# Softmax attention kernel: SyncE's order of maxima rows and stacks, GpSimd's transfers spread over the steps, extra matmuls on other steps

## Chip, cores, metric

One core of a Trainium2 chip runs the whole program in one launch. The metric is the device time of one execution in microseconds (us); lower is better.

## What is computed

The reference is a two-layer block on x of shape (8, 512, 128): a layer norm, softmax attention with 16 heads of width 8, a gate from a mixture of experts, then a second attention and a second gate. The change touches only the program's first part. That part computes the softmax attention, and on the side it sorts the tokens by expert and lays the experts' weights out in HBM for the next part:

```python
q = split_heads(_binlinear(x, Wq, bq)); k = ...; v = ...
att = jnp.einsum('bhtd,bhsd->bhts', q, k) * scale
att = jax.nn.softmax(att, axis=-1)
y = jnp.einsum('bhts,bhsd->bhtd', att, v)
return _binlinear(y, Wp, bp)
...
scores = jax.nn.softmax(x @ gate_w, axis=-1)
topk_w, topk_idx = jax.lax.top_k(scores, K)
```

## The kernel before

The program has three parts, one after the other: `attention0` (the part in question), `moe` and `second_layer`. Each engine has its own instruction list, written out by hand, and engines wait for each other on semaphores.

**Steps.** `attention0` has 8 batches of 4 quads of 4 key tiles: 128 steps, numbered s, with batch b = s // 16 and t = s % 16. In a step TensorE (PE) does four score matmuls (`score`, L480), four matmuls that recompute scores for the row maxima of the step that is eight ahead (`maxima`, L463), and the weighting of values for the step before (`weigh`, L492; it leaves 16 matmul records a step in the profile). ScalarE (ACT) does the four exponentials (L643), VectorE (DVE) two reductions for the maxima (L763). Scores go through three PSUM banks in turn, maxima through two slots, so PE can be ahead of ACT and DVE by those buffers only.

**Maxima.** When a quad's four tiles are reduced, PE turns the maxima (`turn`, L470, at t = 0, 4, 8, 12), DVE splits them in a high and a low part (L773, L775), and SyncE (SP) writes them by eight small DMAs as rows of `q_stack` (`max_rows`, L291). The quad's first score waits for those rows; there are four steps between the turn and that score.

**Extras.** Some steps hold more: `gather` of the finished batch (L507, t = 1, 2), `q_k` of the batch after next (L431, t = 3, 5), `turn_y` (L516, t = 4), `project` (L524, t = 6), `values` of the next batch (L438, t = 9). At step 21 `count` begins the sort by expert.

**Stacks.** After `q_k`, ACT copies the result and GpSimd (POOL) splits it (`split_one`, L365, L367). SP writes the parts to HBM (`spread`, L273, six DMAs of 256 KB) and loads them back in another layout (`stack`, L283, two DMAs of 1 MB). The maxima of a batch's first tile wait for its stack; they run at t = 8 of the batch before. SP's list for each b from -1 is: `max_rows(4b+2)`, `spread(b+2)`, `max_rows(4b+3)`, `stack(b+2)`, `max_rows(4b+4)`, `max_rows(4b+5)`. SP works through it in order, and stops at each wait.

**POOL's transfers.** Before the first step POOL issues one 5.2 MB transfer that pads `sorted_rows` (L387) and four that pack the experts' weights (L390, L392, 3 MB in all). Then it goes on to the splits. Behind the splits of batches 4, 5, 6 and 7 it issues 16 indirect transfers each (`sort_rows`, L399): each scatters 128 rows of 520 bytes from SBUF to `sorted_rows` in HBM. Nothing holds these 64 back but the splits ahead of them and the places they need, so sixteen go out one behind the other.

Of the kernel before, what the change touches and what calls it, by code (L numbers as in the profile page):

```python
# [16 lines left out]
P = 128  # L17
C = 128
B, T = 8, 512
TT = T // P  # L20
NT = B * TT
# [13 lines left out]
EXPERTS, DFF = 8, 256  # L35
CHUNKS = DFF // P
EPS_L1 = 1e-12
TOPK = 2
# [109 lines left out]
def attention0(nc, io, S):  # L148

    scale = DH ** -0.5  # L150
    with ExitStack() as ctx:
# [70 lines left out]
        WRITES = 16 * 2 * len(HALVES)  # L222
        ROWS = 16 * 2 * GH

        COUNT_AT = 21
        units = []
        for s in range(-AHEAD, LAST):
            if s + AHEAD < LAST:
                units.append(("max", s + AHEAD, 0))
            if s + AHEAD < LAST:  # L230
                units.append(("max", s + AHEAD, 1))
            if s >= 16 and s % 16 in (1, 2):
                units.append(("gather", s // 16 - 1, s % 16 - 1))
            if s >= 16 and s % 16 == 6:
# [9 lines left out]
        for s in range(LAST):  # L244
            b, t = s // 16, s % 16
            cols += [("s", s, j) for j in range(GH)]
            if t == 4 and b >= 1:
                cols.append(("y", b - 1, 0))
            if t in (3, 5) and b + 2 < B:
                cols.append(("qk", b + 2, t // 2 - 1))  # L250
            if t == 9 and b + 1 < B:
# [15 lines left out]
        def _(sp):  # L267
# [90 lines left out]
        @block.gpsimd  # L358
        def _(pool):
            def split_one(b, op, done):  # L360
                f, pt = full[op], parts[op]
                wait(pool, col_free, col_no["qk", b, op] + 1)
                if b >= 1:
                    wait(pool, written, WRITES * b)
                pool.tensor_copy(pt[:, 0, :], f[:, :]).then_inc(high, 1)  # L365
                wait(pool, high, 2 * b + op + 1)
                pool.tensor_tensor(pt[:, 1, :], f[:, :], pt[:, 0, :], ALU.subtract).then_inc(done, 1)  # L367

            pool.memset(yn[:, :, :], 1.0).then_inc(ones_set, 1)
            pool.wait_ge(small, 16 * 5)  # L370
            for op in range(2):
                pool.tensor_copy(laid[:, op, :].rearrange("o (d c r) -> o r c d", d=DH, c=NG),
                                 biases[:, op, :].rearrange("o (r c d) -> o r c d", r=GH, c=NG)).then_inc(laid_out, 1)
            for i in range(2):
                pool.memset(va[i][:, :, :, :].bitcast(U32), 0).then_inc(zeroed, 1)
                pool.memset(nmax[i][:, :], 0.0)
                pool.memset(before[i][:, 0:HALF, :], 0.0)
                pool.wait_ge(zeroed, i + 1)
                pool.memset(va[i][:, :, 0::2, DH:DH + 1], 1.0)
                pool.memset(va[i][:, :, 1::2, 2 * DH + 1:2 * DH + 2], 1.0).then_inc(filled, 1)  # L380
                if i == 0:
# [7 lines left out]
            for n, name in enumerate(("w_gate", "w_up")):  # L389
                pool.dma_start(S["packed"][:, :, DFF * n:DFF * (n + 1)], io["L0_ffn_" + name]).then_inc(packed, 16)  # L390
            for k in range(CHUNKS):
                pool.dma_start(S["packed"][:, :, 2 * DFF + k * C:2 * DFF + (k + 1) * C],  # L392
                               io["L0_ffn_w_down"][:, k * P:(k + 1) * P, :]).then_inc(packed, 16)

            def number_rows(k):
                return pool.iota(S["rows"][:, :, IDCOL].bitcast(I32), [[T, B], [1, TT]], base=TOKENS * k, channel_multiplier=TT)

            def sort_rows(k, t, done):
                pool.indirect_dma_start(S["sorted"], bass.IndirectOffsetOnAxis(ap=slot[k][:, t:t + 1], axis=0),  # L399
                                        S["rows"][:, t, :], None).then_inc(done, 16)  # L400

            number_rows(0).then_inc(second_set, 1)
            for b in range(2, B):
                split_one(b, 0, split_q)
                split_one(b, 1, split_k)
                if b == 4:
                    pool.wait_ge(scaled, B)
                    pool.wait_ge(padded, 16)
                    pool.wait_ge(second_set, 1)
                    pool.wait_ge(placed, 2)  # L410
                if b in (4, 5):
                    for t in range(HALF * (b - 4), HALF * (b - 3)):
                        sort_rows(0, t, first_in)
                if b == 6:
                    pool.wait_ge(first_in, 16 * NT)
                    number_rows(1).then_inc(second_set, 1)
                    pool.tensor_copy(S["rows"][:, :, WCOL], second_w[:, :]).then_inc(second_set, 1)
                    pool.wait_ge(second_set, 3)
                    pool.wait_ge(placed, 3)
                if b in (6, 7):  # L420
                    for t in range(HALF * (b - 6), HALF * (b - 5)):
                        sort_rows(1, t, second_in)
            pool.wait_ge(packed, 16 * 4)
            pool.wait_ge(second_in, 16 * NT)

        @block.tensor
        def _(pe):
# [153 lines left out]
            for s in range(LAST):  # L581
                b, t = s // 16, s % 16
                score(s, 0)
                score(s, 1)
                if s + AHEAD < LAST:
                    maxima(s + AHEAD, 0)
                if s >= 1:
                    weigh(s - 1, 0)
                score(s, 2)
                score(s, 3)  # L590
                if s + AHEAD < LAST:
                    maxima(s + AHEAD, 1)
                if t in (1, 2) and b >= 1:
                    gather(b - 1, t - 1)
                if t == 4 and b >= 1:
                    turn_y(b - 1)
                if t in (3, 5) and b + 2 < B:
                    q_k(b + 2, t // 2 - 1)
                if t == 6 and b >= 1:
                    project(b - 1)  # L600
                if s == COUNT_AT:
                    count()
                if t == 9 and b + 1 < B:
# [13 lines left out]
        def _(act):  # L617
# [80 lines left out]
            for s in range(LAST):  # L698
                b, t = s // 16, s % 16
                exps(s)  # L700
                if t == 0 and b >= 1:
                    read_o(b - 1, 1)
                if t == 8:
                    read_o(b, 0)
                if t == 4 and b >= 1:
                    read_y(b - 1)
                if t in (3, 5) and b + 2 < B:
                    read_qk(b + 2, t // 2 - 1)
                if t == 9 and b + 1 < B:
                    read_v(b + 1)  # L710
            read_o(B - 1, 1)
            read_y(B - 1)
# [2 lines left out]
        def _(dve):  # L715
# [237 lines left out]
            for s in range(LAST):  # L953
# [5 lines left out]
                if t in (1, 2) and b >= 1:  # L959
                    divide(b - 1, t - 1)  # L960
                if t == 6 and b >= 1:
                    read_s(b - 1)
                if s == COUNT_AT:
                    counted()
# [966 lines left out]
```

## Time and profile before

| what | value |
|---|---|
| median of 3 runs | 1136.46 us (1131.37 to 1138.95) |
| profiled execution, its own time | 1136.64 us |
| its span, from first to last instruction | 1134.8 us |
| mean granted TensorE clock | 0.883 |
| PE, DVE, ACT busy, share of the span | 84%, 62%, 55% |
| first score matmul of the steps, end of the part | 83.8 us, about 545 us |

Times in the rows are us from the span's start. A row of the timeline is an instruction (or some alike, xN), its start and duration, and in brackets how long its engine was idle ahead of it and what released it. "remote" as releaser means that the semaphore moved long after every instruction that raises it had ended by the profile. The clock is a share of full speed: 1.00 is 2.4 GHz, 0.50 is 1.2 GHz. A stretch by windows names its ends, its length, the busy time of each engine with the number of instruction records, the granted clock, and the DMA engines' share and rate.

### The profile page before, as it was taken

Reading aid. Unit: us, or ns where it says so; the run is one execution under the profiler, and the core shown is the slowest. Engines: PE = TensorE matmul, PEld = TensorE weight load, DVE = VectorE, ACT = ScalarE, POOL = GpSimd, SP = SyncE. Lnnn points to the kernel's source line nnn. Section 1 sums busy time; section 2 is a strip of 40 time slices with the busy share of each in tenths; the row PEclk is TensorE's granted clock in tenths of the full one; section 3 lists DMA queues with packets and bytes.
Section 4 is the critical chain, followed back from the end, with each engine's and each line's share of the span. In section 5 each row is a group of like instructions: output and inputs, shape, how many; then the busy total and the mean of one; then the engine's idle time right before and its main releaser. Section 6 shows DMA issues by size and latency. Waiting matters only on the chain. (4 is left out here: it accounts for less than half of the span.)

```text
span 1134.8 us, 18528 instructions
## 1 busy us (share of the span) xinstructions
PE 949.3 (84%) x6760; PEld 493.8 (44%) x6760; DVE 703.7 (62%) x1074; ACT 627.0 (55%) x1354; POOL 343.1 (30%) x329
## 2 busy tenths in 40 slices
PE   3839999959595976999798988859866999999997
PEld 2713344414242432444587877744222344443443
DVE  5547889947393855994133333864775676677654
ACT  2206667736373755788322222226645777787775
POOL 3301010152406051000055552024553455556300
PEclk9557799958597886999899999959977999999999
DMA  5491212121212222000366665212987699999910
GB/s 193 156 364 45 91 58 77 66 105 39 77 57 94 77 81 90 3 3 8 107 197 197 195 204 160 87 28 56 134 133 96 76 102 118 98 108 105 105 20 19
DMA packets 80607, 114.32 MB, mean 101 GB/s; under 512 B 12834, under 2 KB 57892, under 8 KB 77828
## 3 DMA queue, kind: packets, MB, share of 16 engines
q1 hardware_dynamic: 74228, 95.27, 41.1%
q0 software_dynamic: 6288, 17.86, 4.5%
q8 instruction: 54, 0.88, 0.4%
q14 instruction: 37, 0.30, 0.1%
HBM read 56.00 MB, written 33.57 MB: 79 GB/s over the span
## 5 line engine op out<-in xcount | busy, mean ns | idle before, releaser
L763 DVE TENSOR_REDUCE a_nmax<-quad 128x2 f32<-128x1024 f32 x256 | 303.9, 1220 | 121.9 <-PE quad L463 64.4
L643 ACT ACTIVATE a_probs<-bank 128x512 f32<-128x512 f32 x339 | 191.8, 598 | 103.4 <-PE bank L480 40.3
L1654 ACT ACTIVATE a_late<-quad 128x256 f32<-128x256 f32 (+3 forms) x512 | 180.4, 462 | 44.6 <-PE quad L1443 39.6
L492 PE MATMUL av<-a_probs,a_va 128*32 128x256 f32 x2048 | 179.2, 425 | 5.7 <-ACT a_osb L650 3.2
L480 PE MATMUL bank<-q_stack,k_stack 26*128 26x512 f32 x339 | 147.5, 538 | 26.9 <-ACT a_probs L643 19.6
L1792 DVE SCALAR_TENSOR_TENSOR a_late<-a_late,const 128x512 f32<-128x512 f32 x128 | 116.5, 918 | 74.1 <-ACT a_late L1654 73.7
L463 PE MATMUL quad<-k_stack,q_stack 24*128 24x512 f32 x512 | 142.5, 555 | 15.7 <-DVE a_nmax L763 11.2
L643 ACT ACTIVATE a_probs<-misc 128x512 f32<-128x512 f32 x173 | 103.4, 598 | 79.3 <-PE bank L480 61.5
L1078 POOL DMA_INDIRECT expert_rows<-m_ob,m_xr x78 | 74.6, 957 | 187.2 <-DVE m_ob L1177 167.7
L480 PE MATMUL misc<-q_stack,k_stack 26*128 26x512 f32 x173 | 93.4, 540 | 28.6 <-issue 15.9
L1443 PE MATMUL quad<-q_stack,k_stack 96*128 96x256 bf16 (+3 forms) x512 | 103.9, 304 | 7.6 <-ACT a_late L1654 3.8
L1454 PE MATMUL av<-a_late,a_va 128*32 128x512 f32 (+3 forms) x1024 | 97.0, 452 | 9.4 <-DVE a_late L1792 8.9
L480 PEld LDWEIGHTS bank<-q_stack,k_stack 26*128 26x128 f32 x339 | 57.2, 196 | 106.0 <-issue 53.2
L365 POOL CAST a_parts<-a_full 128x512 fp32r<-128x512 f32 x16 | 9.7, 609 | 284.7 <-ACT a_full L625 284.7
L1170 DVE TENSOR_TENSOR m_hid<-m_act,quad 128x512 f32<-128x512 f32 x55 | 37.2, 684 | 81.6 <-PE quad L1106 39.6
L1443 PEld LDWEIGHTS quad<-q_stack,k_stack 96*128 96x128 bf16 x512 | 44.4, 98 | 86.7 <-ACT a_late L1654 63.3
L492 PEld LDWEIGHTS av<-a_probs,a_va 128*32 128x32 f32 x2048 | 42.0, 112 | 80.2 <-issue 55.7
L1374 POOL TENSOR_TENSOR a_rest<-a_full,a_parts 128x512 f32<-128x512 f32 x32 | 42.3, 1321 | 102.7 <-DVE a_parts L1784 102.0
L399 POOL DMA_INDIRECT sorted_rows<-x_rows,a_slot x64 | 62.0, 968 | 32.9 <-issue 18.3
L463 PEld LDWEIGHTS quad<-k_stack,q_stack 24*128 24x128 f32 x512 | 52.5, 202 | 29.6 <-DVE a_nmax L763 24.9
L480 PEld LDWEIGHTS misc<-q_stack,k_stack 26*128 26x128 f32 x173 | 33.9, 196 | 66.8 <-issue 35.2
L1143 ACT ACTIVATE m_act<-bank 128x512 f32<-128x512 f32 x55 | 32.8, 596 | 53.2 <-PE bank L1101 41.4
(255 smaller groups left out, 1412.2 us busy)
## 6 DMA issues: line engine op xcount, KB each, us to landing
m_wu<-packed_weights SPq DMA_DIRECT2D x39, 384.0 KB
spread<-a_parts SPq DMA_DIRECT2D x48, 256.0 KB
q_stack<-a_parts SPq DMA_DIRECT2D x96, 128.0 KB, 7.6
k_stack<-a_parts SPq DMA_DIRECT2D x96, 128.0 KB, 7.8
q_stack<-spread SPq DMA_DIRECT2D x8, 1024.0 KB, 5.1
k_stack<-spread SPq DMA_DIRECT2D x8, 1024.0 KB, 7.3
sorted_rows<-in_shape_constants POOLq DMA_DIRECT2D x1, 5200.0 KB, 22.8
m_xr<-sorted_rows SPq DMA_DIRECT2D x39, 130.0 KB, 2.9
```

The lines of the kernel that those rows point to most:

```text
L399: pool.indirect_dma_start(S["sorted"], bass.IndirectOffsetOnAxis(ap=slot[k][:, t:t + 1], axis=0), S["rows"][:, t, :], None).then_inc(done, 16)
L463: last = pe.matmul(row_slot(n)[:, k, :], qs[b % 4][at, c, qt * P:(qt + 1) * P].bitcast(F32R), ks[b % 4][at, c, :].bitcast(F32R), start=Tru ...
L480: pe.matmul(col_bank(n)[:, :], ks[b % 4][at, c, kt * P:(kt + 1) * P].bitcast(F32R), qs[b % 4][at, c, :].bitcast(F32R), start=True, stop=Tr ...
L492: last = pe.matmul(av[STRIP * j:STRIP * (j + 1), at], va[b % 2][:, kt, GH * j + c, :], probs[:, (GH * s + j) % 8, at], start=(kt == 0 and ...
L643: act.activation(probs[:, (GH * s + j) % 8, :], col_bank(n)[:, :], ACT.Exp, scale=scale).then_inc(col_free, 1)
L763: dve.tensor_reduce(nmax[quad % 2][:, at:at + 2 * TT:TT], row_slot(n)[:, :, :], AX_X, ALU.max, negate=True)\
L1078: pool.indirect_dma_start(S["outcome"], bass.IndirectOffsetOnAxis(ap=to, axis=0), ob[u % NX][:, k, :], None).then_inc(returned[u % NX], 16)
L1374: pool.tensor_tensor(r[:, :], f[:, :], pt[:, 0, :], ALU.subtract).then_inc(rested, 1)
L1443: pe.matmul(quad[:, n % 4, kt * P:T], ks[par][:, h, kt * P:(kt + 1) * P], qs[par][:, h, kt * P:T], start=True, stop=True).then_inc(s_mm, 1)
L1454: last = pe.matmul(av[STRIP * j:STRIP * (j + 1), kt * P:T], va[par][:, kt, GH * g + j, :], probs[:, (64 * b + 4 * t + j) % 12, kt * P:T], ...
L1654: act.activation(probs[:, (64 * b + n) % 12, kt * P:T], quad[:, n % 4, kt * P:T], ACT.Square, bias=1.0, scale=0.25)\
L1792: dve.scalar_tensor_tensor(out=blocks, in0=blocks, scalar=1.0, in1=S["tri"][:, None, :].broadcast_to([P, GH, P]), op0=ALU.add, op1=ALU.mul ...
```

## The change

The extras get steps of their own by a table: `gather` at t = 1 and 3, `turn_y` at 5, `project` at 7, `q_k` at 9 and 11, `values` at 13, `count` at step 22. On SP `spread(b+2)` moves behind `max_rows(4b+4)` and `stack(b+2)` behind `max_rows(4b+5)`. On POOL the padding becomes five transfers of 1.04 MB at steps 4, 10, 14, 18, 24, the packing one each at steps 28, 33, 38, 43, and the sorting one each at steps 48 to 111; each waits until PE has done the weighting of two steps before its own step.

```diff
-        COUNT_AT = 21
+        GATHER_AT, TURN_AT, PROJECT_AT, QK_AT, VALUES_AT, COUNT_AT = (1, 3), 5, 7, (9, 11), 13, 22
...
                         max_rows(NG * b + 2 + c)
-                    if c == 0 and b + 2 < B:
+                    if c == 2 and b + 2 < B:
                         spread(b + 2, 0)
                         spread(b + 2, 1)
-                    if c == 1 and b + 2 < B:
+                    if c == 3 and b + 2 < B:
                         stack(b + 2)
...
-            pads = io["shape_constants"][:, CONST_COLS + PAIR_COLS:].rearrange("p (o n) -> p o n", o=1)
-            pool.dma_start(S["sorted"].rearrange("(m p n) c -> p m (n c)", p=P, n=PADS),
-                           pads.broadcast_to([P, ROOM * UNIT // (P * PADS), PADS * ROW])).then_inc(padded, 16)
...
+            def lay_pads(m):
+                pads = io["shape_constants"][:, CONST_COLS + PAIR_COLS:]
+                pool.dma_start(S["sorted"][P * PADS * m:P * PADS * (m + 1), :].rearrange("(p n) c -> p (n c)", p=P), pads).then_inc(padded, 16)
...
+            PAD_STEPS, PACK_STEPS, SORT_STEP = (4, 10, 14, 18, 24), (28, 33, 38, 43), 48
             number_rows(0).then_inc(second_set, 1)
-            for b in range(2, B):
-                split_one(b, 0, split_q)
-                split_one(b, 1, split_k)
...
+            for s in range(LAST):
+                b, t = s // 16, s % 16
+                if t in QK_AT and b + 2 < B:
+                    split_one(b + 2, QK_AT.index(t), (split_q, split_k)[QK_AT.index(t)])
+                if s in PAD_STEPS:
+                    wait(pool, av_mm, s - 1)
+                    lay_pads(PAD_STEPS.index(s))
+                if s in PACK_STEPS:
+                    wait(pool, av_mm, s - 1)
+                    pack_weights(PACK_STEPS.index(s))
+                k, n = (s - SORT_STEP) // NT, (s - SORT_STEP) % NT
+                if s >= SORT_STEP and k < TOPK:
...
+                    wait(pool, av_mm, s - 1)
+                    sort_rows(k, n, (first_in, second_in)[k])
```

SP's list at the start, from the loads of the second layer's weights to the stack of batch 1 (a_nparts are the split maxima of a quad, a_parts the split projections, spread the HBM buffer); the rest of its list is shifted in the same way, batch by batch:

```order
 L336 DMA a_probs<-in_L_attn_Wo 128x128
 L337 DMA a_sel<-in_shape_constants 128x288
-L273 DMA spread<-a_parts 32x4x512 x6
+L291 DMA q_stack<-a_nparts 1x4x128 x8
+L273 DMA spread<-a_parts 32x4x512 x6
+L291 DMA q_stack<-a_nparts 1x4x128 x8
 L283 DMA q_stack<-spread 128x2048
 L283 DMA k_stack<-spread 128x2048
```

The rows of quad 0 moved ahead of the six spread transfers of batch 1, and those of quad 1 ahead of its stack.

POOL's list before, from the splits of batch 4 (q, then k) to the first split of batch 5 (a_slot holds the places of the sorted rows):

```order
L365 CAST a_parts<-a_full 128x512 [waits a0_written,a0_col_free]
L367 TENSOR_TENSOR a_parts<-a_full,a_parts 128x512 [waits a0_high]
L399 DMA sorted_rows<-x_rows,a_slot 10240x130 [waits a0_second_set,a0_placed,a0_padded,a0_scaled]
L399 DMA sorted_rows<-x_rows,a_slot 10240x130 x15
L365 CAST a_parts<-a_full 128x512 [waits a0_written,a0_col_free]
```

POOL's list now, from the first sorting transfer (step 48) over the splits of batch 5:

```order
L402 DMA sorted_rows<-x_rows,a_slot 10240x130 [waits a0_placed,a0_second_set,a0_av_mm,a0_padded,a0_scaled]
L402 DMA sorted_rows<-x_rows,a_slot 10240x130 [waits a0_av_mm] x8
L365 CAST a_parts<-a_full 128x512 [waits a0_written,a0_col_free]
L367 TENSOR_TENSOR a_parts<-a_full,a_parts 128x512 [waits a0_high]
L402 DMA sorted_rows<-x_rows,a_slot 10240x130 [waits a0_av_mm] x2
L365 CAST a_parts<-a_full 128x512 [waits a0_written,a0_col_free]
L367 TENSOR_TENSOR a_parts<-a_full,a_parts 128x512 [waits a0_high]
L402 DMA sorted_rows<-x_rows,a_slot 10240x130 [waits a0_av_mm] x14
```

Each sorting transfer moved from a block of sixteen to a step of its own, with a wait on PE's weighting (a0_av_mm) ahead of it.

## Rows read from the trace of the kernel before

**Rows 1.** Windows of L492's instructions, batches 1 to 6, from first weighting to next:

```profile
142.00:191.90 49.90, 20.91 (x260) 5.10 (x261) 0.96 0.21 76
191.90:258.60 66.70, 24.21 (x256) 5.36 (x256) 0.77 0.20 73
258.60:326.90 68.30, 22.52 (x256) 5.26 (x256) 0.80 0.20 71
326.90:392.60 65.70, 21.68 (x258) 5.21 (x259) 0.84 0.21 74
392.60:459.70 67.10, 22.16 (x260) 5.24 (x263) 0.82 0.20 73
459.70:504.10 44.40, 20.45 (x260) 5.03 (x263) 1.00 0.01 3
```

**Rows 2.** Windows of L492's instructions: two bursts of sorting transfers, one stretch without:

```profile
278.00:302.00 24.00, 3.86 (x40) 0.83 (x40) 0.66 0.32 111
...
411.00:435.00 24.00, 3.64 (x40) 0.83 (x40) 0.67 0.33 111
442.00:478.00 36.00, 16.97 (x208) 4.13 (x208) 0.99 0.16 61
```

**Rows 3.** The page's group of L399, then the timeline in the second burst:

```profile
L399 POOL DMA_INDIRECT sorted_rows<-x_rows,a_slot x64 | 62.0, 968 | 32.9 <-issue 18.3
...
278.78 1.00 POOL L399 DMA_INDIRECT sorted_rows<-x_rows,a_slot  x1 [0.16 <-issue]
...
280.92 0.49 PE L480 MATMUL bank<-q_stack,k_stack 26*128 26x512 f32 x1
...
283.57 0.60 ACT L643 ACTIVATE a_probs<-bank 128x512 f32<-128x512 f32 x1 [1.96 <-PE bank L480]
...
293.56 0.60 ACT L643 ACTIVATE a_probs<-bank 128x512 f32<-128x512 f32 x1 [8.01 <-remote]
...
298.45 1.23 DVE L763 TENSOR_REDUCE a_nmax<-quad 128x2 f32<-128x1024 f32 x1 [12.22 <-remote]
```

**Rows 4.** Waits of the whole span (us in total, times, longest us):

```profile
DVE a_nmax L763 <- remote: 56.0, 9, 12.2
...
ACT a_probs L643 <- remote: 46.3, 8, 10.0
```

**Rows 5.** Timeline at the first indirect transfers of the experts' part:

```profile
565.68 0.96 POOL L1078 DMA_INDIRECT expert_rows<-m_ob,m_xr  x1 [134.10 <-DVE m_ob L1177]
568.40 0.60 ACT L1143 ACTIVATE m_act<-bank 128x512 f32<-128x512 f32 x1 [0.48 <-issue]
569.77 0.96 POOL L1078 DMA_INDIRECT expert_rows<-m_ob,m_xr  x1 [0.30 <-issue]
572.26 0.60 ACT L1143 ACTIVATE m_act<-bank 128x512 f32<-128x512 f32 x1 [1.50 <-PE bank L1101]
```

**Rows 6.** Timeline of the start, and one later group of SP's maxima rows:

```profile
63.14 0.28 DVE L775 TENSOR_TENSOR a_nparts<-quad,a_nparts 16x128 fp32r<-16x128 f32 x1
66.99 0.33 SPq L283 DMA_DIRECT2D q_stack<-spread  x1
67.99 40.88 SPq L291 DMA_DIRECT2D q_stack<-a_nparts  x24
83.83 0.28 PEld L480 LDWEIGHTS misc<-q_stack,k_stack 26*128 26x128 f32 x1 [15.05 <-issue]
...
273.74 4.88 SPq L291 DMA_DIRECT2D q_stack<-a_nparts  x8
```

**Rows 7.** The pads' issue (KB, us to landing), and the landing of L283's stacks:

```profile
sorted_rows<-in_shape_constants POOLq DMA_DIRECT2D x1, 5200.0 KB, 22.8
...
DMA to landing us min/median/max: 4.7/7.0/13.8
```

**Rows 8.** Timeline of extras in batch 3: one projection, one turn of y:

```profile
268.24 1.12 PE L431 MATMUL misc<-xnT,wT 128*128 128x512 f32 x2
...
271.60 0.66 PE L516 MATMUL bank<-const,a_yn 128*128 128x128 f32 x4
```

More of the change, by code:

```diff
@@ L231, in attention0 @@
                 units.append(("max", s + AHEAD, 1))
-            if s >= 16 and s % 16 in (1, 2):
-                units.append(("gather", s // 16 - 1, s % 16 - 1))
-            if s >= 16 and s % 16 == 6:
+            if s >= 16 and s % 16 in GATHER_AT:
+                units.append(("gather", s // 16 - 1, GATHER_AT.index(s % 16)))
+            if s >= 16 and s % 16 == PROJECT_AT:
                 units.append(("proj", s // 16 - 1, 0))
@@ L246, in attention0 @@
             cols += [("s", s, j) for j in range(GH)]
-            if t == 4 and b >= 1:
+            if t == TURN_AT and b >= 1:
                 cols.append(("y", b - 1, 0))
-            if t in (3, 5) and b + 2 < B:
-                cols.append(("qk", b + 2, t // 2 - 1))
-            if t == 9 and b + 1 < B:
+            if t in QK_AT and b + 2 < B:
+                cols.append(("qk", b + 2, QK_AT.index(t)))
+            if t == VALUES_AT and b + 1 < B:
                 cols.append(("v", b + 1, 0))
@@ L385, in _, with pack_weights @@
             split_one(1, 1, split_k)
-            pads = io["shape_constants"][:, CONST_COLS + PAIR_COLS:].rearrange("p (o n) -> p o n", o=1)
-            pool.dma_start(S["sorted"].rearrange("(m p n) c -> p m (n c)", p=P, n=PADS),
-                           pads.broadcast_to([P, ROOM * UNIT // (P * PADS), PADS * ROW])).then_inc(padded, 16)
[L389 to L393, printed above, removed]
+            def lay_pads(m):
+                pads = io["shape_constants"][:, CONST_COLS + PAIR_COLS:]
+                pool.dma_start(S["sorted"][P * PADS * m:P * PADS * (m + 1), :].rearrange("(p n) c -> p (n c)", p=P), pads).then_inc(padded, 16)
+            def pack_weights(n):
+                if n < 2:
+                    pool.dma_start(S["packed"][:, :, DFF * n:DFF * (n + 1)], io["L0_ffn_" + ("w_gate", "w_up")[n]]).then_inc(packed, 16)
+                else:
+                    k = n - 2
+                    pool.dma_start(S["packed"][:, :, 2 * DFF + k * C:2 * DFF + (k + 1) * C],
+                                   io["L0_ffn_w_down"][:, k * P:(k + 1) * P, :]).then_inc(packed, 16)
             def number_rows(k):
@@ L400, in sort_rows @@
                                         S["rows"][:, t, :], None).then_inc(done, 16)
+            PIECES = ROOM * UNIT // (P * PADS)
+            PAD_STEPS, PACK_STEPS, SORT_STEP = (4, 10, 14, 18, 24), (28, 33, 38, 43), 48
             number_rows(0).then_inc(second_set, 1)
-            for b in range(2, B):
-                split_one(b, 0, split_q)
-                split_one(b, 1, split_k)
[L406 to L422, printed above, removed]
@@ new lines, in _ @@
+            for s in range(LAST):
+                b, t = s // 16, s % 16
+                if t in QK_AT and b + 2 < B:
+                    split_one(b + 2, QK_AT.index(t), (split_q, split_k)[QK_AT.index(t)])
[7 more added lines that the diff above has]
+                if s >= SORT_STEP and k < TOPK:
+                    if k == 0 and n == 0:
+                        pool.wait_ge(scaled, B)
+                        pool.wait_ge(padded, 16 * PIECES)
+                        pool.wait_ge(second_set, 1)
+                        pool.wait_ge(placed, 2)
+                    if k == 1 and n == 0:
+                        pool.wait_ge(first_in, 16 * NT)
+                        number_rows(1).then_inc(second_set, 1)
+                        pool.tensor_copy(S["rows"][:, :, WCOL], second_w[:, :]).then_inc(second_set, 1)
+                        pool.wait_ge(second_set, 3)
+                        pool.wait_ge(placed, 3)
+                    wait(pool, av_mm, s - 1)
+                    sort_rows(k, n, (first_in, second_in)[k])
@@ L592, in _ @@
                     maxima(s + AHEAD, 1)
-                if t in (1, 2) and b >= 1:
-                    gather(b - 1, t - 1)
-                if t == 4 and b >= 1:
+                if t in GATHER_AT and b >= 1:
+                    gather(b - 1, GATHER_AT.index(t))
+                if t == TURN_AT and b >= 1:
                     turn_y(b - 1)
-                if t in (3, 5) and b + 2 < B:
-                    q_k(b + 2, t // 2 - 1)
-                if t == 6 and b >= 1:
+                if t in QK_AT and b + 2 < B:
+                    q_k(b + 2, QK_AT.index(t))
+                if t == PROJECT_AT and b >= 1:
                     project(b - 1)
@@ L602, in _ @@
                     count()
-                if t == 9 and b + 1 < B:
+                if t == VALUES_AT and b + 1 < B:
                     values(b + 1)
@@ L704, in _ @@
                     read_o(b, 0)
-                if t == 4 and b >= 1:
+                if t == TURN_AT and b >= 1:
                     read_y(b - 1)
-                if t in (3, 5) and b + 2 < B:
-                    read_qk(b + 2, t // 2 - 1)
-                if t == 9 and b + 1 < B:
+                if t in QK_AT and b + 2 < B:
+                    read_qk(b + 2, QK_AT.index(t))
+                if t == VALUES_AT and b + 1 < B:
                     read_v(b + 1)
@@ L958, in _ @@
                     maxima(s + AHEAD, 1)
-                if t in (1, 2) and b >= 1:
-                    divide(b - 1, t - 1)
-                if t == 6 and b >= 1:
+                if t in GATHER_AT and b >= 1:
+                    divide(b - 1, GATHER_AT.index(t))
+                if t == PROJECT_AT and b >= 1:
                     read_s(b - 1)
```

## Prediction

> **What bounds the kernel now.** I read first the windows of the weighting matmuls, which work as a clock of the steps: 16 records are one step. Six batches stand in [rows 1]. Batch 6, with no sorting transfer, no projection and the full clock, takes 44.4 us. Batches 2 to 5 take 66.7, 68.3, 65.7 and 67.1 us for the same number of records. Shorter windows show where the time goes [rows 2]: a stretch of 36 us without sorting transfers holds 208 records, 13 steps. A stretch of 24 us around one burst of sixteen sorting transfers holds 40, or 2.5 steps, where 36 us for 13 steps would give 8.7. The clock in these stretches is 0.66, against 0.99.
>
> The timeline tells what stands still in a burst [rows 3]. The reader is to look for an engine that starts long after the work it needs has ended. The score matmul at 280.92 ends at 281.41; the exponential that reads it starts at 283.57, 2.2 us late, though ACT had been idle for 1.96 us. Later in the burst ACT and DVE are idle for 8.01 and 12.22 us, and the releaser is "remote": the semaphore moved long after the matmul's end by the profile. Over the span such waits come to 56.0 us on DVE and 46.3 us on ACT [rows 4]. So TensorE's signals are late while POOL's indirect transfers follow each other at (62.0 + 18.3) / 64 = 1.25 us [rows 3]. ACT and DVE then starve, PE runs out of free banks, and the idle PE is granted the half clock.
>
> Last I read the start. Quad 0's maxima are split at 63.42; SP has a spread and a stack ahead of the rows, issues the stack at 66.99, the rows from 67.99, and PE begins the steps at 83.83 after 15.05 us of idling [rows 6]. The rows go out behind 2 MB of stack and beside POOL's pads, which take 22.8 us to land [rows 7].
>
> **The change, part by part.** The sum is made against the profiled execution's own 1136.64 us, which is 0.2 us from the median of the runs. Nothing moves behind the first part, so its end shifts all the rest.
>
> Sorting transfers. They are not fewer; 64 go out at one a step. What the four bursts cost is the excess of batches 2 to 5. An undisturbed batch with its two projections takes 44.4 + 2 x 1.12 = 46.6 us [rows 1, 8]. Batch 2 still holds DVE's routing work, as batch 1 does, so I take batch 1's 49.9 us for it [rows 1]. The excess is 267.8 - (49.9 + 3 x 46.6) = 78.1 us, or 1.22 us a transfer, half clock included. How much of it stays at one transfer a step is the main unknown. From below it is nothing: the nearest case is the experts' part, where POOL starts from rest. There four indirect transfers go out between 565.68 and 569.77, ACT at 568.40 had idled for 0.48 us, and the first long idling is the 1.50 us ahead of 572.26, behind the fifth [rows 5]. So it takes several close transfers to hold PE up, and a step of 2.8 us (36 / 13) leaves each more than twice the 1.25 us of a burst. From above it is all 78.1 us. I take 0.1 us a transfer, near the lower end because that is where the row nearest in kind stands: 6.4 us. The net is -71.7 us. Where a split of 1.9 us stands ahead of a transfer, POOL issues two in a row and then waits again; two in a row did no harm in [rows 5].
>
> The Trainium skill, page "SBUF — State Buffer", section "Who interferes with whom", says that DMA never contends with a compute engine and that only the pair of ports of VectorE and GpSimd is shared. By that rule a scatter from SBUF can't hold PE up, and PE's lull would have a cause that stays; the trace does not agree so far, as four bursts and four lulls coincide [rows 1, 2].
>
> Start. After the change SP issues quad 0's rows from 63.42. Eight take 4.88 us [rows 6], and with no pads or stack in flight I allow two more for the last to land: an estimate, as their row has no landing, and 1 MB of a stack needs 4.7 us at best [rows 7]. That is 70.2 us, about when PE ends its first maxima (83.83 - 15.05 = 68.8). The gain is 83.8 - 70.2 = 13.6 us. What is late next: batch 1's spread follows at 68.3 and its stack at about 79; with the median landing of 7.0 us, at worst 13.8 [rows 7], it is in by 87 to 94. PE needs it at step 8, which at the half-clock pace of the start (3.5 us) is 70 + 28 = 98.
>
> Pads and packing. Nine transfers of some 1 MB that had only the start to disturb now go out at steps 4 to 43. By the pads' row one piece is in flight for 22.8 / 5 = 4.6 us. Lower bound nothing; upper bound 9 x 4.6 = 41 us if each delays maxima rows or a stack that PE waits for. Rows have four steps (11 us) and need 4.88 + 2; a stack is issued two steps into the batch and has six steps, 17 us, for 7.0 + 4.6. I take 3 us, near the lower end, as both margins hold.
>
> The Trainium skill, page "DMA: Bandwidth & Descriptors", section "Issuing engines are not separate DMA queues", says that transfers issued by any engine run on the same 16 DMA engines and interleave. It speaks against moving POOL's nine transfers beside SP's; by the fit in its section "Anatomy of one DMA", a piece of 1.04 MB takes an estimated 4.4 us, so nine in full would be 40 us.
>
> Extras. Gather, project, projections and values cost what they cost on any step, since PE is nearly full. `turn_y` shared its step with the turn of a quad, where PE waits for DVE anyway, and now stands alone: at most its 0.66 us [rows 8], I take 0.4, seven times: +2.8 us. Two steps apart may save small waits on DVE's slots; I count nothing.
>
> SP's later order. The maxima rows move ahead of spread and stack, and both come two quads later than before, as `q_k` does. Nothing queued behind them is due sooner than the four or eight steps above: no gain or loss.
>
> Sum: 1136.64 - 13.6 - 71.7 + 3 + 2.8 = 1057 us.
>
> **Rivals.**
> A lone transfer still holds PE's signals. For it: the first late start in [rows 3] comes after three transfers, so one may do part of that. Against: [rows 5]. At half the burst's price, 0.61 us, 64 transfers keep 39 us: 1057 - 6.4 + 39 = 1090.
>
> The nine plain transfers land in front of rows and stacks. For it: the start, where rows waited behind such traffic [rows 6]. Against: the margins above. At 41 us instead of 3: 1095.
>
> The lulls have another cause, and only the start is gained: 1136.6 - 13.6 + 3 + 2.8 = 1129. That is also the case in which the change doesn't spread anything, POOL falling behind until transfers bunch again. For it: late signals at 283.57 fall beside a spread of SP. Against: ACT's 8.01 us and DVE's 12.22 us fall after it.
>
> Slower: each single transfer makes one signal of its step late by the full 2.2 us of [rows 3], and DVE, which has one slot ahead and no slack in a step, never makes it up. 64 x 2.2 = 141 us in place of the 6.4: 1057 - 6.4 + 141 = 1192. Against: the pace of [rows 5], where ACT's waits stay as they were for four transfers. It decides from (78.1 + 13.6 - 5.8) / 64 = 1.34 us a transfer.
>
> **How the numbers follow.** The forecast of 1057 has 0.72, with a range of its own of 1040 (no cost of transfers, an early full clock at the start) to 1075. A lone transfer's hold (1090) has 0.12, the nine transfers (1095) 0.07, another cause (1129) 0.06, slower (1192) 0.03. Faster by over 1% (below 1125, about what a measurement of this kernel can tell from no change) are the first three, 0.91; the fourth lies within 1%, 0.06; slower 0.03. The range from 1038 to 1092 holds the forecast, most of the second case and part of the third.
>
> **What would show it.** Right: batches 2 to 5 take 47 to 51 us each with a clock near 1.0; "remote" waits of ACT and DVE fall from 102 to under 15 us; the first score starts near 70. Wrong: exponentials that start over 1 us late once a step from step 48 to 111 (first rival, or the slower one), PE waiting for maxima rows or for stacks at t = 8 of batches 0 to 2 (second), or lulls of 15 us that remain with one transfer a step (third).

## Result and profile after

The changed kernel takes 1048.7 us (median of 10 runs, 1043.2 to 1053.0) against 1133.1 us for the kernel before (10 runs, 1131.2 to 1139.0). The ratio is 0.9248 with a 95% interval of 0.9223 to 0.9272. The profiled execution took 1050.06 us with a span of 1048.3 us; for the kernel before these were 1136.64 and 1134.8 us. The forecast was 1057 us. The change inserts ten lines, so L492 of before is L502 here, L480 is L490, L463 is L473, L643 is L653, L763 is L773.

Windows of the weighting matmuls, batches 1 to 6 (stretch, length, PE and weight loads busy, clock, DMA share, GB/s):

```profile
129.60:178.60 49.00, 20.45 (x257) 5.04 (x257) 1.00 0.40 142
178.60:227.80 49.20, 20.91 (x259) 5.10 (x259) 0.97 0.34 122
227.80:275.20 47.40, 20.46 (x260) 5.04 (x261) 1.00 0.30 103
275.20:322.70 47.50, 20.42 (x256) 5.00 (x256) 1.00 0.29 101
322.70:370.50 47.80, 20.45 (x256) 5.03 (x256) 1.00 0.29 103
370.50:415.60 45.10, 20.48 (x260) 5.07 (x261) 1.00 0.21 72
```

Against [rows 1], batches 2 to 5 went from 267.8 to 191.9 us, 75.9 less, and the clock from 0.77 to 0.84 up to 0.97 to 1.00. Batches 1 and 6 are within 0.9 us of what they were.

The page's group of the sorting transfers, and the timeline where three of them bunch, those of steps 75 to 77 (t = 11 to 13 of batch 4):

```profile
L402 POOL DMA_INDIRECT sorted_rows<-x_rows,a_slot x64 | 62.3, 973 | 98.6 <-PE av L502 95.2
```

```profile
310.04 0.99 POOL L402 DMA_INDIRECT sorted_rows<-x_rows,a_slot  x1 [0.16 <-PE av L502]
...
311.33 0.99 POOL L402 DMA_INDIRECT sorted_rows<-x_rows,a_slot  x1 [0.30 <-issue]
...
312.63 0.97 POOL L402 DMA_INDIRECT sorted_rows<-x_rows,a_slot  x1 [0.30 <-issue]
...
314.91 1.23 DVE L773 TENSOR_REDUCE a_nmax<-quad 128x2 f32<-128x1024 f32 x1 [1.30 <-PE quad L473]
315.04 0.97 POOL L402 DMA_INDIRECT sorted_rows<-x_rows,a_slot  x1 [1.45 <-PE av L502]
```

POOL now idles 98.6 us ahead of its transfers, almost all of it waiting for PE's weighting, where [rows 3] had 32.9 us. In the waits of the span ACT's exponentials and DVE's maxima have no "remote" row any more, where [rows 4] had 102 us. What is left is the bunch: POOL's split at t = 11 holds a transfer up, three then start 1.3 us apart, and DVE idles 1.30 us behind the third. The experts' part, which is as before, keeps its "remote" rows.

Timeline of the start, and the page's groups of the scores in the same banks and of the pads:

```profile
63.90 0.28 DVE L785 TENSOR_TENSOR a_nparts<-quad,a_nparts 16x128 fp32r<-16x128 f32 x1
64.20 5.11 SPq L291 DMA_DIRECT2D q_stack<-a_nparts  x8
...
69.36 3.85 SPq L273 DMA_DIRECT2D spread<-a_parts  x6
70.41 0.28 PEld L490 LDWEIGHTS misc<-q_stack,k_stack 26*128 26x128 f32 x1 [0.89 <-issue]
```

```profile
L490 PE MATMUL bank<-q_stack,k_stack 26*128 26x512 f32 x340 | 139.7, 518 | 2.5 <-DMA q_stack<-a_nparts 1.5
...
sorted_rows<-in_shape_constants POOLq DMA_DIRECT2D x5, 1040.0 KB, 5.2
```

The first score moved from 83.83 [rows 6] to 70.41 us. A megabyte of pads lands in 5.2 us, and over all steps PE waited 1.5 us for maxima rows in front of those scores. PE's last maxima ahead of the first score end at 70.03 us, so that score comes almost as soon as PE is free.

By the profiles the 86.5 us of the span are: start 13.4, batches 2 to 5 75.9, and everything else 2.8 us the other way (by difference).

### The profile page after: what moved, and what is told of

It reads as the page before. It is cut to its first block and busy times, and to the rows that moved or that the text cites. A ratio compares the mean times of both kernels' runs of the same rounds, so it can differ in the third digit from the quotient of the medians.

```text
span 1048.3 us, 18532 instructions
## 1 busy us (share of the span) xinstructions
PE 927.1 (88%) x6760; PEld 484.4 (46%) x6760; DVE 701.7 (67%) x1074; ACT 624.5 (60%) x1354; POOL 345.7 (33%) x333
## 5 line engine op out<-in xcount | busy, mean ns | idle before, releaser
L773 DVE TENSOR_REDUCE a_nmax<-quad 128x2 f32<-128x1024 f32 x256 | 302.9, 1221 | 39.9 <-PE quad L473 36.7
L653 ACT ACTIVATE a_probs<-bank 128x512 f32<-128x512 f32 x340 | 191.1, 598 | 55.0 <-PE bank L490 31.9
L502 PE MATMUL av<-a_probs,a_va 128*32 128x256 f32 x2048 | 171.8, 409 | 0.9 <-ACT a_probs L653 0.6
L473 PE MATMUL quad<-k_stack,q_stack 24*128 24x512 f32 x512 | 137.3, 535 | 10.7 <-DVE a_nmax L773 7.3
L490 PE MATMUL bank<-q_stack,k_stack 26*128 26x512 f32 x340 | 139.7, 518 | 2.5 <-DMA q_stack<-a_nparts 1.5
L653 ACT ACTIVATE a_probs<-misc 128x512 f32<-128x512 f32 x172 | 102.9, 598 | 48.2 <-PE bank L490 36.6
L402 POOL DMA_INDIRECT sorted_rows<-x_rows,a_slot x64 | 62.3, 973 | 98.6 <-PE av L502 95.2
L1180 DVE TENSOR_TENSOR m_hid<-m_act,quad 128x512 f32<-128x512 f32 x55 | 37.2, 684 | 82.9 <-PE quad L1116 40.9
L490 PE MATMUL misc<-q_stack,k_stack 26*128 26x512 f32 x172 | 89.6, 521 | 1.5 <-issue 1.0
L490 PEld LDWEIGHTS bank<-q_stack,k_stack 26*128 26x128 f32 x340 | 54.3, 189 | 73.5 <-issue 38.0
L1453 PEld LDWEIGHTS quad<-q_stack,k_stack 96*128 96x128 bf16 x512 | 44.6, 98 | 88.3 <-ACT a_late L1664 63.6
L502 PEld LDWEIGHTS av<-a_probs,a_va 128*32 128x32 f32 x2048 | 41.3, 110 | 72.4 <-issue 49.2
L473 PEld LDWEIGHTS quad<-k_stack,q_stack 24*128 24x128 f32 x512 | 50.6, 195 | 26.3 <-DVE a_nmax L773 23.0
L1148 ACT ACTIVATE m_xt<-quad 128x256 f32<-128x256 f32 x39 | 15.0, 384 | 77.3 <-PE quad L1097 54.5
L490 PEld LDWEIGHTS misc<-q_stack,k_stack 26*128 26x128 f32 x172 | 32.8, 190 | 38.6 <-issue 18.7
```

The source lines that it names most:

```text
L473: last = pe.matmul(row_slot(n)[:, k, :], qs[b % 4][at, c, qt * P:(qt + 1) * P].bitcast(F32R), ks[b % 4][at, c, :].bitcast(F32R), start=Tru ...
L490: pe.matmul(col_bank(n)[:, :], ks[b % 4][at, c, kt * P:(kt + 1) * P].bitcast(F32R), qs[b % 4][at, c, :].bitcast(F32R), start=True, stop=Tr ...
L502: last = pe.matmul(av[STRIP * j:STRIP * (j + 1), at], va[b % 2][:, kt, GH * j + c, :], probs[:, (GH * s + j) % 8, at], start=(kt == 0 and ...
L653: act.activation(probs[:, (GH * s + j) % 8, :], col_bank(n)[:, :], ACT.Exp, scale=scale).then_inc(col_free, 1)
L773: dve.tensor_reduce(nmax[quad % 2][:, at:at + 2 * TT:TT], row_slot(n)[:, :, :], AX_X, ALU.max, negate=True)\
L1453: pe.matmul(quad[:, n % 4, kt * P:T], ks[par][:, h, kt * P:(kt + 1) * P], qs[par][:, h, kt * P:T], start=True, stop=True).then_inc(s_mm, 1)
```

## Experiments

"Steps 48 to 111" are batches 3 to 6, in which the changed kernel sorts. Each kernel was compared with the kernel before on the same chip.

| kernel | us, median | ratio to before, 95% | steps 48 to 111, us |
|---|---|---|---|
| changed kernel | 1048.7 | 0.9248 [0.9223, 0.9272] | 187.8 |
| group16 | 1122.6 | 0.9887 [0.9842, 0.9933] | 262.6 |
| group4 | 1089.2 | 0.9644 [0.9555, 0.9733] | 231.7 |
| group2 | 1058.4 | 0.9358 [0.9303, 0.9414] | 197.6 |
| sort_behind | 1129.2 (one run) | | 184.7 |
| spaced16 | 1045.7 | 0.9244 [0.9176, 0.9311] | 184.9 |
| plain16 | 1043.8 | 0.9228 [0.9161, 0.9294] | 184.7 |
| sorting_alone | 1064.5 | 0.9390 [0.9326, 0.9455] | 195.5 |
| pads_at_start | 1052.2 | 0.9266 [0.9242, 0.9289] | |
| stack_first | 1048.4 | 0.9226 [0.9195, 0.9257] | |
| old_extras | 1045.3 | 0.9247 [0.9192, 0.9303] | 185.2 |
| refined | 1040.2 | 0.9192 [0.9146, 0.9238] | 183.6 |
| filled | 1042.9 | 0.9222 [0.9180, 0.9265] | |

### The bursts put back (group16)

```diff
-                    wait(pool, av_mm, s - 1)
-                    sort_rows(k, n, (first_in, second_in)[k])
+                    if n % 16 == 0:
+                        wait(pool, av_mm, s - 1)
+                        for m in range(16):
+                            sort_rows(k, n + m, (first_in, second_in)[k])
```

> The changed kernel with one edit: the sorting transfers go out sixteen in a row, at steps 48, 64, 80 and 96. Theory A (transfers close behind each other hold back PE's signals): the four lulls of 16 us and more come back, batches 3 to 6 take about 66 us each in place of 47, and the time is 1049 + 76 = 1125 us. Rival B (the lulls had another cause, such as SP's order or the extras on neighbouring steps): no lull, 1047 to 1053 us.

Measured 1122.6 us. Windows of the weighting matmuls, batches 3 to 6, then the timeline of the first burst:

```profile
224.50:292.20 67.70, 22.20 (x260) 5.30 (x261) 0.85 0.21 74
292.20:356.80 64.60, 22.20 (x258) 5.22 (x260) 0.82 0.22 73
356.80:423.90 67.10, 22.32 (x259) 5.29 (x261) 0.82 0.21 74
423.90:487.10 63.20, 22.78 (x258) 5.29 (x258) 0.81 0.15 50
```

```profile
226.92 0.97 POOL L402 DMA_INDIRECT sorted_rows<-x_rows,a_slot  x1 [0.30 <-issue]
...
228.32 0.49 PE L492 MATMUL bank<-q_stack,k_stack 26*128 26x512 f32 x1
...
231.76 1.23 DVE L775 TENSOR_REDUCE a_nmax<-quad 128x2 f32<-128x1024 f32 x1 [5.24 <-remote]
...
234.77 0.79 PE L492 MATMUL misc<-q_stack,k_stack 26*128 26x512 f32 x1
...
240.94 0.97 POOL L402 DMA_INDIRECT sorted_rows<-x_rows,a_slot  x1 [0.30 <-issue]
245.28 1.08 ACT L655 ACTIVATE a_probs<-bank 128x512 f32<-128x512 f32 x2 [15.21 <-remote]
245.30 1.23 DVE L775 TENSOR_REDUCE a_nmax<-quad 128x2 f32<-128x1024 f32 x1 [6.33 <-remote]
245.93 0.79 PE L492 MATMUL bank<-q_stack,k_stack 26*128 26x512 f32 x1 [10.37 <-ACT a_probs L655]
```

The lulls are back, with everything else of the change in place. ACT had idled 15.21 us and starts 3.4 us after the last transfer of the burst has ended on POOL; DVE follows within 0.02 us, and PE, idle 10.37 us, behind them. Rival B is out. The ends of matmuls are modelled, so one may ask whether PE itself stood at the matmul that ACT waits for. It did not: the score that ACT reads at 245.28 is the one of 228.32, and PE began another score, further down its list, at 234.77, 10.5 us before ACT started.

### No sorting in the steps (sort_behind)

```diff
-            PAD_STEPS, PACK_STEPS, SORT_STEP = (4, 10, 14, 18, 24), (28, 33, 38, 43), 48
+            PAD_STEPS, PACK_STEPS, SORT_STEP = (4, 10, 14, 18, 24), (28, 33, 38, 43), LAST
...
-            for s in range(LAST):
+            for s in range(LAST + TOPK * NT):
...
-                    wait(pool, av_mm, s - 1)
+                    wait(pool, av_mm, LAST - 1)
```

> The changed kernel with one edit: no sorting transfer goes out in the steps; all 64 follow the last one in one row. The whole time is longer by 64 x 1.27 = 81 us for the row itself, about 1130 us; what is read is the part up to the last step, which holds everything but the sorting. If 64 lone transfers cost the predicted 6.4 us, the steps from 48 to 111 take 6 us less than in the changed kernel; if they cost nothing, the same within 1 us; by the first rival (0.61 us each) 39 us less.

The windows of batches 3 to 6:

```profile
229.30:276.00 46.70, 20.45 (x256) 5.03 (x256) 1.00 0.22 81
276.00:322.70 46.70, 20.48 (x260) 5.07 (x260) 1.00 0.22 82
322.70:369.40 46.70, 20.46 (x260) 5.05 (x262) 1.00 0.22 82
369.40:414.00 44.60, 20.41 (x256) 4.99 (x256) 1.00 0.13 50
```

184.7 us against the changed kernel's 187.8: the 64 transfers keep 3.1 us, 0.05 each, half of what was predicted and more than the nothing of the second case. The run also prices the bursts without any other difference: 262.6 - 184.7 = 77.9 us.

### Two and four in a row (group2, group4)

The edit is that of group16 with 2 and 4 in place of 16.

> The changed kernel with one edit: the sorting transfers go out two in a row at every second step from step 48. Theory A (a stop needs several transfers close behind each other; two do not make one): 1047 to 1055 us, with no batch over 50 us. Rival F (every transfer that follows closely on another costs the burst's 1.22 us, however few they are): 32 x 1.22 = 39 us more, 1088 us, batches 3 to 6 at 57 us.

> The changed kernel with one edit: the sorting transfers go out four in a row at every fourth step from step 48. Theory A: three close ones made signals 0.8 us late in the changed kernel, so sixteen groups of four cost 1 to 2 us each, 1065 to 1081 us. Rival F (1.22 us for each that follows closely on another): 48 x 1.22 = 59 us more, 1107 us. If the price came only from the half clock that a long stop brings, it would be under 1055 us.

The sums of the windows of batches 3 to 6, group2 and then group4:

```profile
sum 197.60, PE 82.41 PEld 20.28; mean PE 20.60 PEld 5.07
```

```profile
sum 231.70, PE 98.64 PEld 21.94; mean PE 24.66 PEld 5.49
```

Over the 184.7 without sorting, the 32 pairs cost 12.9 / 32 = 0.40 us each, the 16 fours 47.0 / 16 = 2.9, the 4 sixteens 77.9 / 4 = 19.5. Both theories missed: group2's 1058.4 lies between A (up to 1055) and F (1088), group4's 1089 between A (up to 1081) and F (1107); the case of the half clock alone (under 1055) is out. The pairs' price isn't that of the bunches behind splits: in batch 6, which has no splits, it is (47.5 - 44.6) / 8 = 0.36 us. So the price begins with the second transfer and grows faster than the row, to nearly the row's length at sixteen (16 x 1.27 = 20.3 us). The fours and sixteens contain time at a lower clock: 0.74 to 0.90 in group4's batches. The waits of DVE's maxima by "remote" come to 18.0 us in group4's steps; group2's steps have none, so that a pair holds signals in the same way is likely, but not shown.

### The row loosened, and plain transfers (spaced16, plain16)

```diff
                         for m in range(16):
                             sort_rows(k, n + m, (first_in, second_in)[k])
+                            pool.memset(spare[:, :], 0.0).then_inc(spaced, 1)
+                            pool.wait_ge(spaced, NT * k + n + m + 1)
```

> The changed kernel with the sorting transfers sixteen in a row at steps 48, 64, 80 and 96, but with a fill of a spare tile of some 0.75 us by POOL behind each, so that they start about every 2.1 us in place of 1.27. Theory K (a signal is held only until a gap comes between two transfers): each gap lets the signals out, steps 48 to 111 take under 200 us, 1047 to 1062 us. Rival L (many in one row are what counts, or something drains slower than one in 2.1 us): held signals pile up over the row again, steps 48 to 111 take 245 us or more, 1105 us or more.

```diff
-                pool.indirect_dma_start(S["sorted"], bass.IndirectOffsetOnAxis(ap=slot[k][:, t:t + 1], axis=0),
-                                        S["rows"][:, t, :], None).then_inc(done, 16)
+                at = P * (NT * k + t)
+                pool.dma_start(S["sorted"][at:at + P, :], S["rows"][:, t, :]).then_inc(done, 16)
```

> The changed kernel with the sorting transfers sixteen in a row as in the run of that name, but each a plain transfer by POOL of the same 128 rows of 520 bytes to fixed places in the same buffer, so the rows are not sorted by expert and the experts' results differ from the reference. Theory I (it is the indirect transfers that hold PE's signals): no lull, steps 48 to 111 take 185 to 190 us, 1047 to 1053 us in all. Rival J (any 64 transfers of 128 rows that POOL issues in a row hold them): the lulls are as with the indirect ones, steps 48 to 111 take 245 to 265 us, 1105 to 1125 us.

POOL's timeline in spaced16 and the sum of batches 3 to 6, then the same of plain16:

```profile
230.46 0.98 POOL L404 DMA_INDIRECT sorted_rows<-x_rows,a_slot  x1 [0.28 <-POOL a_spare L437]
231.43 0.78 POOL L437 MEMSET a_spare<- 128x800 f32 x1
232.49 0.97 POOL L404 DMA_INDIRECT sorted_rows<-x_rows,a_slot  x1 [0.28 <-POOL a_spare L437]
```

```profile
sum 184.90, PE 81.78 PEld 20.12; mean PE 20.44 PEld 5.03
```

```profile
225.36 8.54 POOL L403 DMA_DIRECT2D sorted_rows<-x_rows  x16 [8.13 <-PE av L504]
```

```profile
sum 184.70, PE 81.82 PEld 20.19; mean PE 20.46 PEld 5.05
```

Both answers are clear, and both times lie a little below the ranges written down. Indirect transfers that start 2.03 us apart, sixteen in a row, cost 0.2 us in 64: theory K stands, L falls. Plain transfers of the same rows go out 0.53 us apart (8.54 / 16), much closer than the indirect ones, and cost nothing: theory I stands. So it is neither the bytes nor their number, but indirect transfers with 0.30 us between them. Whether the gap or POOL's wait for its fill lets the signals out was not separated.

### The sorting alone (sorting_alone)

The kernel before with the new sorting loop: in the changed kernel the table of the extras, SP's two conditions and the place of pads and packing go back.

> The kernel before with one edit: the sorting transfers go out one a step from step 48; pads, packing, SP's order and the steps of the extras are those of before. Theory A: the four bursts' excess goes, 1133 - 72 to 1133 - 78 = 1055 to 1061 us, and the first score stays near 84 us. Rival B: 1125 to 1135 us.

Measured 1064.5 us, 71.1 below before, 3.5 above the upper end. Windows of batches 0 and 3 to 6:

```profile
88.30:137.60 49.30, 23.45 (x260) 5.38 (x262) 0.87 0.21 77
```

```profile
235.20:286.30 51.10, 21.36 (x260) 5.15 (x260) 0.93 0.27 95
286.30:334.90 48.60, 20.45 (x260) 5.04 (x261) 1.00 0.28 100
334.90:385.90 51.00, 21.63 (x260) 5.16 (x260) 0.93 0.27 95
385.90:430.70 44.80, 20.42 (x256) 5.01 (x256) 1.00 0.08 25
```

The spreading carries the gain. Batches 3 and 5 lose 3.7 and 3.2 us against the changed kernel's. At the splits' old steps POOL sends two and three transfers in a row behind a split (from 247.80 and 254.32 us in batch 3), and the clock falls to 0.93. Which other edit mends this in the changed kernel was not tried alone.

### The start (pads_at_start, stack_first)

Pads and packing ahead of the first step, as before:

```diff
+            pool.dma_start(S["sorted"].rearrange("(m p n) c -> p m (n c)", p=P, n=PADS),
+                           pads.broadcast_to([P, ROOM * UNIT // (P * PADS), PADS * ROW])).then_inc(padded, 16)
+            for n in range(4):
+                pack_weights(n)
```

> The changed kernel with one edit: the pads (one transfer of 5.2 MB) and the four packing transfers go out before the first step again. Theory C (the rows of quad 0 have to get past both the stack and the pads; with the stack behind them they pass the pads' traffic at little cost): the first score moves from 70 to 72 to 75 us, 1051 to 1054 us. Rival D (the pads alone make the rows late): first score at 80 us or later, 1059 to 1063 us. Rival E (the nine transfers on the steps cost more than the start gains by their absence): 1040 to 1047 us.

SP's old order for batch 1 alone:

```diff
-                    if c == 2 and b + 2 < B:
+                    if c == (2 if b >= 0 else 0) and b + 2 < B:
...
-                    if c == 3 and b + 2 < B:
+                    if c == (3 if b >= 0 else 1) and b + 2 < B:
```

> The changed kernel with one edit: at the start alone SP issues spread and stack of batch 1 ahead of the rows of quads 0 and 1 again; the pads stay on the steps. Theory C (2 MB of stack ahead of the rows are most of the old wait): the first score moves from 70 to 78 to 82 us, 1057 to 1061 us. Rival D (the pads alone make the rows late): the rows are issued some 4 us later and the first score is at 74 to 75 us, 1053 to 1054 us.

SP's queue at the start in the kernel before and in stack_first; then the start of pads_at_start:

```profile
49.84 3.83 SPq L273 DMA_DIRECT2D spread<-a_parts  x6
```

```profile
50.90 3.83 SPq L273 DMA_DIRECT2D spread<-a_parts  x6
56.76 0.33 SPq L283 DMA_DIRECT2D q_stack<-spread  x1
57.13 0.43 SPq L283 DMA_DIRECT2D k_stack<-spread  x1
```

```profile
63.09 5.93 SPq L291 DMA_DIRECT2D q_stack<-a_nparts  x8
...
74.19 0.28 PEld L489 LDWEIGHTS misc<-q_stack,k_stack 26*128 26x128 f32 x1 [5.77 <-issue]
```

With the pads on the steps, the old order of SP costs nothing: the first score comes at 70.72 us, the time is 1048.4. Both theories missed it. The rows show why: without the pads the spread is in by 56.76, 5.9 us after its issue, and the stack leaves before the rows are wanted. In the kernel before the spread left at 49.84 and the stack only at 66.99 [rows 6], 17.2 us later, as the spread shared the DMA engines with the pads. With the pads at the start and the new order, SP no longer waits there, and the first score is at 74.19: theory C. So either edit by itself does most of the start: 9.6 of the 13.4 us by SP's order with the pads at the start, 13.1 by pads and packing on the steps with SP's old order.

### The extras (old_extras)

```diff
-        GATHER_AT, TURN_AT, PROJECT_AT, QK_AT, VALUES_AT, COUNT_AT = (1, 3), 5, 7, (9, 11), 13, 22
+        GATHER_AT, TURN_AT, PROJECT_AT, QK_AT, VALUES_AT, COUNT_AT = (1, 2), 4, 6, (9, 11), 13, 21
```

> The changed kernel with one edit: gather at t = 1 and 2, turn_y at 4, project at 6 and count at step 21 as before; q_k and values stay at 9, 11 and 13. Theory G (as predicted: extras two steps apart bring nothing, and turn_y by itself costs 0.4 us seven times): 1045 to 1048 us. Rival H (the two steps between extras save waits): 1052 to 1060 us.

Measured 1045.3 us; steps 48 to 111 take 185.2 us, 2.6 less. The ratios of the two kernels don't differ (0.9247, 0.9248), so the size rests on the profiles. Batch 7, in which neither kernel sorts, takes 40.3 us in place of 40.7 from its first weighting to its last: 0.4 a batch. The rest of the 2.6 stands in batches with sorting transfers, where the extras may also change how these bunch. Theory H, that the new steps save waits, is out.

### A better version, and one that isn't (refined, filled)

```diff
-        GATHER_AT, TURN_AT, PROJECT_AT, QK_AT, VALUES_AT, COUNT_AT = (1, 3), 5, 7, (9, 11), 13, 22
+        GATHER_AT, TURN_AT, PROJECT_AT, QK_AT, VALUES_AT, COUNT_AT = (1, 2), 4, 6, (9, 11), 13, 21
...
+            SORT_STEPS = [s for s in range(SORT_STEP, LAST) if not (s // 16 + 2 < B and s % 16 in (9, 10, 11, 12))][:TOPK * NT]
...
-                k, n = (s - SORT_STEP) // NT, (s - SORT_STEP) % NT
-                if s >= SORT_STEP and k < TOPK:
+                k, n = SORT_STEPS.index(s) // NT if s in SORT_STEPS else TOPK, (SORT_STEPS.index(s) % NT if s in SORT_STEPS else 0)
+                if k < TOPK:
```

> The changed kernel with two edits: gather, turn_y, project and count at their old steps (t = 1, 2, 4, 6; 21), and no sorting transfer at t = 9 to 12 of batches 3 to 5, where the splits made two or three follow closely; the 64 end at step 123. From the runs so far: the three bunches cost 0.7 to 1.1 us each in batches 3 to 5 (47.4 to 47.8 us against 46.7 without sorting), and the extras 2.6 us over four batches: 1049 - 3 - 3 = 1043 us, 1041 to 1046. If both were noise of one profile: 1047 to 1050 us.

```profile
sum 183.60, PE 81.81 PEld 20.17; mean PE 20.45 PEld 5.04
```

Measured 1040.2 us (1033.6 to 1043.0), below the medians of the changed kernel and of old_extras. The sum above shows 4.2 us less in steps 48 to 111 than in the changed kernel; the 12 transfers that moved behind them cost nothing there, as batch 7 takes 40.3 us, the same as in old_extras, which has none in it. The spans differ by 11.5 us (1036.8 against 1048.3), but 5.0 of these lie behind the steps, where the two kernels are the same. They ran on different chips and their intervals just overlap, so a gain is likely, and its size is open.

```diff
+            wait(pe, col_free, 4)
             for s in range(-AHEAD, 0):
                 maxima(s + AHEAD, 0)
+                filler()
                 maxima(s + AHEAD, 1)
+                filler()
```

> The refined kernel with one more edit: 16 extra matmuls of 128x128 whose result nobody reads stand among PE's first maxima, where PE waits 0.34 us for DVE between two of them. If the half clock from 54 us on comes from PE's idling there, the full clock comes earlier, batch 0 takes 47 to 52 us in place of 55, and the time is 3 to 8 us below the refined kernel's. If not, it is the same or up to 4 us longer.

It was the second case: 1042.9 us, within the interval of refined, and batch 0 still took 54.5 us. These 16 matmuls among the maxima did not bring the full clock sooner; they moved the first score from 69.0 to 73.2 us.

## Why the prediction was right, and where it missed

**Bursts.** The price of 78.1 us was read from [rows 1] as an excess over an undisturbed batch of 46.6 us. The runs have 77.9 us and 46.7 us. That part holds as it stands.

**What remains at one a step.** Predicted 6.4 us, measured 3.1: the term was twice too large, and one reason for it was wrong. "It takes several close transfers to hold PE up", and two in a row "did no harm in [rows 5]": a pair costs 0.40 us in the steps. [rows 5] ends at 572.26 us, which was too early. Over the experts' part of the same trace DVE waits by the same releaser (us in total, times, longest us):

```profile
DVE m_hid L1170 <- remote: 23.5, 6, 5.0
```

What carried the forecast is its other reason, the distance: a step of 2.9 us (46.7 / 16) leaves more than the 2.03 us that were enough in spaced16. No row that the prediction quotes shows such a distance to be enough, so this was in part luck. Of the 3.1 us, 2.6 lie in batches 3 to 5, where a split made three transfers bunch.

**Start.** Predicted 13.6, measured 13.4 us at the first score (63.42 + 4.88 + 2 is 70.3, not 70.2). The cause was named one link short: "the rows go out behind 2 MB of stack and beside POOL's pads". The stack was late itself, because of the pads; with the pads on the steps the order of SP, to which the sum gave the rows' early issue, was not needed. How much of the 13.4 us lasts is less sure: sorting_alone has the old start, but ran batch 0 in 49.3 us at a clock of 0.87, and is at step 48 only 7.4 us later (235.2 against 227.8).

**Plain transfers.** Predicted 3 us; PE's waits show 1.8. Its score matmuls wait that long for maxima rows (1.5 us into one tile, 0.3 into the other) against 0.2 us in the kernel before, and in pads_at_start, without these transfers on the steps, they have no such wait. The length of the batches doesn't show it: batches 0 and 1 took as long as before (103.8 and 103.7 us), and pads_at_start needed 107.4. As sorting_alone, which has none of them on the steps either, took 99.4 us at a higher clock, some 4 us stay possible. The Trainium skill, page "DMA: Bandwidth & Descriptors", section "Issuing engines are not separate DMA queues", by which transfers of all issuing engines run on the same DMA engines, is borne out at the start: SP's spread took 17.2 us beside POOL's pads and 5.9 without them.

**turn_y.** Predicted 0.4 us a batch, 2.8 in seven. Against old_extras all moved extras together cost 0.4 in batch 7, the predicted size, and 2.6 over batches 3 to 6, which is somewhat more; turn_y was not moved alone.

**The sum.** 1057 against 1048.7 us. The profiled execution came down 86.6 us in place of 79.6. Of these 7.0 us, 5.8 lie in batches 2 to 5: 3.8 in the residue there (2.6 against 6.4), 1.1 in batch 2 (49.2 against 49.9 + 0.4) and 0.9 in the undisturbed length of the other three (46.7 against 46.6 + 0.4). The other 1.2 lie outside them and are not more than single stretches vary: what stands behind the steps, the same in both kernels, took 1.5 us longer.

**Rivals.** A lone transfer at 0.61 us is out (0.05), and so is the slower case at 2.2 us. The nine plain transfers in front of rows and stacks at 41 us: out, with 1.8 us of waits for rows. Another cause: out by group16.

**The rule on SBUF.** The prediction set the Trainium skill's page "SBUF — State Buffer", section "Who interferes with whom", against the coincidence of bursts and lulls: by it DMA never contends with a compute engine. Plain transfers of the same data from the same tile cost nothing (184.7 us), as the rule has it. What close indirect transfers hold back is PE's signals, as ACT's 15.21 us by "remote" show while PE goes on to later matmuls.

What stays open is which part of the chip holds these signals. The experts' part still sends its indirect transfers in close groups (78, in [rows 5] the first of them), and in the changed kernel DVE's L1180 there still waits 17.0 us by "remote"; spacing them was not tried.

## What to carry to other kernels

A "remote" wait behind a matmul, beside indirect transfers that start 1.27 us apart, is the thing to look for: its price here grew from 0.40 us for two to nearly the length of the row for sixteen (19.5 us), and 2.03 us between starts or plain transfers made it vanish. Spacing them over the steps is good; a fill of 0.78 us between them did the same. A wait that sits behind a big transfer should be followed one link further back: here the stack that stood in the way was itself held up by transfers that nobody needed yet.

## Hardware behaviour that was not expected

- Only waits for PE were seen held: in group16's sorting steps ACT's exponentials and DVE's maxima wait 51.0 and 23.3 us by "remote", while no wait of PE for ACT or DVE has that releaser. The other way the signal was prompt within a burst: the reduction that begins at 231.76 ends at 232.99, and the PE matmul that waited for it starts at 233.04.
- Some signals come out within a burst, late (DVE at 231.76, 5.24 us idle); the last ones come out together behind it: after a burst of 20 us, ACT at 245.28 and DVE at 245.30, 3.4 us behind the end of the last transfer on POOL.
- POOL issues a plain transfer of 128 rows in 0.53 us, an indirect one of the same rows in 1.27 us, and the closer ones did no harm.
